# Convolved features turned by VectorE in 32x32 blocks instead of by TensorE, with two weights' rows in block order

**Profile.** How to read it: one execution, slowest core, us unless ns; L and a number is a source line. 1 busy time by engine, 2 the same in 40 slices (tenths; PEclk the granted TensorE clock), 3 DMA queues, 4 the chain that set the end, 5 groups by cost and what they waited for, 6 DMA issues and landing times.

```text
span 387.9 us, 6193 instructions
## 1 busy us (share of the span) xinstructions
PE 363.5 (94%) x2200; PEld 321.0 (83%) x2200; DVE 280.8 (72%) x495; ACT 149.6 (39%) x277; POOL 160.5 (41%) x140
## 2 busy tenths in 40 slices
PE   3999789897999999999999999999999996899996
PEld 2689678786898998989898998889898985797795
DVE  2858998876687948985788848994589747785343
ACT  4645754461325422642336321551244413431200
POOL 4486755875346305660447215730246025410000
PEclk9999999998999999999999999999999998999999
DMA  8838104010322112410340022110341003202101
GB/s 277 308 95 294 29 20 144 2 27 3 108 84 82 29 53 82 135 27 0 108 143 28 18 84 92 41 27 0 125 148 21 8 29 108 81 2 81 54 29 54
DMA packets 22642, 29.87 MB, mean 77 GB/s; under 512 B 2400, under 2 KB 12768, under 8 KB 22624
## 3 DMA queue, kind: packets, MB, share of 16 engines
q1 hardware_dynamic: 21872, 28.18, 22.5%
q10 hardware_dynamic: 752, 1.45, 1.1%
HBM read 19.13 MB, written 8.39 MB: 71 GB/s over the span
## 4 chain that ended last, share of the span: by engine, by line
PE 70%; DVE 2%; DMA 2%; ACT 1%; issue 1%; POOL 0%; SPq 0%
PE rows L401 9%; PE feat L401 8%; PE rows L403 8%; PE rows L402 8%; PE feat L402 8%; PE feat L403 8%; PE score L401 4%; PE score L403 4%; PE score L402 4%; PE aux L401 2%; PE aux L402 2%; PE aux L403 2%; PE aux L541 1%; DMA swap<-x 1%; PE score L456 1%
## 5 line engine op out<-in xcount | busy, mean ns | idle before, releaser
L1008 POOL TENSOR_TENSOR soft<-soft,smx 128x512 f32<-128x512 f32 x32 | 33.7, 1052 | 49.7 <-DVE smx L1230 49.5
L995 POOL TENSOR_TENSOR vdiag<-tmp,keep 128x1024 fp32r<-128x1024 f32 x8 | 15.8, 1971 | 88.6 <-PE aux L403 88.5
L767 ACT ACTIVATE soft<-soft 128x512 f32<-128x512 f32 x32 | 20.1, 630 | 66.5 <-POOL soft L1008 66.3
L1019 POOL TENSOR_TENSOR soft<-soft,srec 128x512 f32<-128x512 f32 x32 | 35.7, 1119 | 14.5 <-DVE srec L1237 14.2
L401 PE MATMUL feat<-y,wd 128*128 128x256 f32 x128 | 36.7, 287 | 0.0
L401 PE MATMUL feat<-c,wq 128*128 128x256 f32 x128 | 36.6, 286 | 0.0
L402 PE MATMUL feat<-y,wd 128*128 128x256 f32 x128 | 36.2, 283 | 0.0
L403 PE MATMUL feat<-y,wd 128*128 128x256 f32 x128 | 36.2, 283 | 0.0
L403 PE MATMUL feat<-c,wq 128*128 128x256 f32 x128 | 36.2, 283 | 0.0
L402 PE MATMUL feat<-c,wq 128*128 128x256 f32 x128 | 36.1, 282 | 0.0
L724 ACT ACTIVATE probsT<-soft 128x512 fp32r<-128x512 f32 x32 | 19.9, 631 | 23.7 <-DVE soft L1248 23.6
(11 more groups left out here) (236 smaller groups left out, 1133.2 us busy)
## 6 DMA issues: line engine op xcount, KB each, us to landing
xin<-swap SPq DMA_DIRECT2D x16, 256.0 KB, 2.5
x<-in_x SPq DMA_DIRECT2D x14, 256.0 KB, 2.6
swap<-x SPq DMA_DIRECT2D x14, 256.0 KB, 2.4
out<-x SPq DMA_DIRECT2D x14, 256.0 KB, 2.0
staging<-in_x SPq DMA_DIRECT2D x6, 512.0 KB, 4.4
kdiag<-kv_hl SPq DMA_DIRECT2D x60, 32.0 KB, 2.0
wq_raw<-in_wq SPq DMA_DIRECT2D x2, 512.0 KB, 8.5
wo_raw<-in_wo SPq DMA_DIRECT2D x2, 512.0 KB, 10.7
```

The costliest lines, as they stand in the source:

```text
L767: act.activation(soft[:, p, :], soft[:, p, :], ACT.Exp).then_inc(s_exp, 1)
L995: pool.tensor_tensor(vdiag[:, 0:2 * GB * 4 * HD].rearrange("p (n c d) -> p n c d", c=4, d=HD), vnat.rearrange("p (n e) -> p n e", e=2 * HD ...
L1008: pool.tensor_tensor(s, s, smx[:, p, :].unsqueeze(2).to_broadcast((P, 2 * HC, SEQ)), ALU.subtract).then_inc(s_sub, 1)
L1019: pool.tensor_tensor(s, s, srec[:, p, :].unsqueeze(2).to_broadcast((P, 2 * HC, SEQ)), ALU.mult).then_inc(s_norm, 1)
```

**Old kernel.**

- median of 3 runs: 390.12 us (387.92 to 391.19)
- profiled execution, its own time: 389.7 us
- its span: 387.9 us
- TensorE matmul busy: 363.5 us, 94%
- VectorE busy: 280.8 us, 72%
- ScalarE busy: 149.6 us, 39%
- GpSimd busy: 160.5 us, 41%
- mean granted TensorE clock: 0.991 of full

**Task.**

```python
# x: (64, 32, 512)
x = x + attention(mix(x, cond), Wq, Wkv, Wo)          # 32 heads of 16, one shared K and V
y = conv1d(x, weight, groups=4, taps=9) + (c @ c_weight.T)[:, :, None] + fside[None, :, None]
base  = einsum('bsi,oi->bso', y, W_org)
q     = y.mean(axis=1) @ Wq2.T                        # one vector a sequence
coef  = softmax(q @ keys.T / sqrt(128))               # 8 experts
h     = einsum('bsi,eir->bser', y, lora_down)         # rank 64
x = x + base + einsum('be,bser,ero->bso', coef, h, lora_up)
```

**Change tried.** VectorE turns the features with its own transpose, which turns each 32x32 block of 128x512 where it stands and does not move blocks between partition groups. After it, a partition group of 32 holds one phase of the columns rather than one quarter of the positions, so the rows of `wd` and `worg`, and the rows that the expert keys' product gives, are put in that order: each of the two weights is loaded by four transfers of 32 partitions in place of two of 128, and the expert product is 16 small matmuls in place of 4. ScalarE adds the context for both halves, VectorE for none. The order of some steps on VectorE and ScalarE changes with it.

```diff
+            def load_by_block(name):
+                rows = w_d[name].rearrange("(c l) (r n) -> r l c n", l=SEQ, r=PH)
+                for r in range(PH):
+                    sp.dma_start(raw[name][SEQ * r:SEQ * (r + 1)], rows[r]).then_inc(w_in[name][0], 16)
...
             def experts():
                 for t in range(PH):
-                    mm = pe.matmul(aux[:, 0, t * EXPERTS:(t + 1) * EXPERTS], kp("wq2")[:, t * P:(t + 1) * P],
-                                   kp("keysT"), start=True, stop=True)
+                    for r in range(PH):
+                        at = r * P + t * SEQ
+                        mm = pe.matmul(aux[SEQ * r:SEQ * (r + 1), 0, t * EXPERTS:(t + 1) * EXPERTS],
+                                       kp("wq2")[:, at:at + SEQ], kp("keysT"), start=True, stop=True)
...
-            def transpose_y(b, q):
-                pe.wait_ge(y_t[q], b + 1)
-                for m in range(4):
-                    mm = pe.transpose(ytbank[q][:, m * P:(m + 1) * P], tmp[:, q, m * P:(m + 1) * P], kp("ident"))
-                mm.then_inc(yt_mm, 1)
...
                 conv(b, 1)
-                transpose_y(b, 0)
                 queries(g + 1, 3)
-                transpose_y(b, 1)
...
-            def y_context(b):
-                act.wait_ge(y_mm, NQ * b + 1)
+            def y_context(b, q):
+                act.wait_ge(y_mm, NQ * b + q + 1)
+                if q == 1 and not is_last(b):
+                    act.wait_ge(v_ready, b + 2)
                 for m in range(4):
-                    last = act.activation(tmp[:, 0, m * P:(m + 1) * P], ybank[0][:, m * P:(m + 1) * P], ACT.Identity,
-                                          bias=ctxb[:, bass.ds(b * GB + m, 1)])
-                last.then_inc(y_t[0], 1)
+                    last = act.activation(tmp[:, q, m * P:(m + 1) * P], ybank[q][:, m * P:(m + 1) * P], ACT.Identity,
+                                          bias=ctxb[:, bass.ds(b * GB + 4 * q + m, 1)])
+                last.then_inc(y_t[q], 1)
...
-                y_context(b)
+                y_context(b, 0)
                 if more:
                     act.wait_ge(c1_mm, NQ * (g + 3))
                 probs_split(g, 0)
                 y_split(b, 0)
+                if more:
+                    c1_bias(g + 2, 0)
+                y_context(b, 1)
                 probs_split(g, 1)
                 y_split(b, 1)
                 if more:
-                    c1_bias(g + 2, 0)
                     c1_bias(g + 2, 1)
...
-            def y_context(b):
-                q = 1
-                dve.wait_ge(y_mm, NQ * b + q + 1)
-                if not is_last(b):
-                    dve.wait_ge(v_ready, b + 2)
-                dve.tensor_tensor(
-                    tmp[:, q, :].rearrange("p (b j) -> p b j", b=4), ybank[q].rearrange("p (b j) -> p b j", b=4),
-                    ctxb[:, bass.ds(b * GB + 4 * q, 4)].unsqueeze(2).to_broadcast((P, 4, P)), add)\
-                   .then_inc(y_t[q], 1)
+            def y_transpose(b, q):
+                dve.wait_ge(y_t[q], b + 1)
+                dve.transpose(ytbank[q], tmp[:, q, :]).then_inc(y_tr, 1)
...
                 s_total(g, 2)
+                y_transpose(b, 0)
                 s_transpose(g, 1, False)
-                y_context(b)
+                s_total(g, 3)
                 y_rest(b, 0)
-                s_total(g, 3)
+                y_transpose(b, 1)
                 y_rest(b, 1)
...
             s_total(g, 2)
-            y_context(b)
+            y_transpose(b, 0)
+            y_transpose(b, 1)
             s_shifted(g, 3, False)
             y_rest(b, 0)
...
-            y_context(g)
+            y_transpose(g, 0)
             out_residual(b, 0)
+            y_transpose(g, 1)
             y_rest(g, 0)
```

More of the change, by code:

```diff
@@ L60 @@
 WEIGHTS = ["wq", "wo", "wd", "worg", "wu"]
+BY_BLOCK = ["wd", "worg"]
 MLP_N = START_AT["sel"][0]
@@ L247, in build @@
         xph_hi, xph_lo = sem("xph_hi"), sem("xph_lo")
-        y_mm, y_t, yt_mm = sem("y_mm"), [sem(f"y_t{q}") for q in range(NQ)], sem("yt_mm")
+        y_mm, y_t, y_tr = sem("y_mm"), [sem(f"y_t{q}") for q in range(NQ)], sem("y_tr")
         y_sum, y_hi, y_lo = sem("y_sum"), sem("y_hi"), sem("y_lo")
@@ L333, in _ @@
             load_first_x(2)
-            load_weight("worg")
+            load_by_block("worg")
             sp.wait_ge(zeroed, 3)
@@ L341, in _ @@
                              kv_hl[src:src + HD, :, :].bitcast(F32)).then_inc(k_spread, 16)
-            load_weight("wd")
+            load_by_block("wd")
             for q in range(NQ):
@@ L707, in _ @@
             conv(g, 1)
[L708 to L711, removed]
+            lora_up(b, 1)
             base(g, 0)
@@ L730, in split_weight @@
             def split_weight(name, c):
-                act.wait_ge(w_in[name][c // 2], 16)
+                if name in BY_BLOCK:
+                    act.wait_ge(w_in[name][0], 16 * PH)
+                else:
+                    act.wait_ge(w_in[name][c // 2], 16)
                 copy(W[name][:, HI, c, :], raw[name][:, c, :]).then_inc(w_hi[name], 1)
@@ L782, in xph_split @@
                      xin[:, q * DIM:(q + 1) * DIM].rearrange("p (b j) -> p b j", b=4)).then_inc(xph_hi, 1)
-            def y_context(b):
-                act.wait_ge(y_mm, NQ * b + 1)
+            def y_context(b, q):
+                act.wait_ge(y_mm, NQ * b + q + 1)
+                if q == 1 and not is_last(b):
+                    act.wait_ge(v_ready, b + 2)
                 for m in range(4):
-                    last = act.activation(tmp[:, 0, m * P:(m + 1) * P], ybank[0][:, m * P:(m + 1) * P], ACT.Identity,
-                                          bias=ctxb[:, bass.ds(b * GB + m, 1)])
-                last.then_inc(y_t[0], 1)
+                    last = act.activation(tmp[:, q, m * P:(m + 1) * P], ybank[q][:, m * P:(m + 1) * P], ACT.Identity,
+                                          bias=ctxb[:, bass.ds(b * GB + 4 * q + m, 1)])
+                last.then_inc(y_t[q], 1)
             def y_split(b, q):
-                act.wait_ge(yt_mm, NQ * b + q + 1)
+                act.wait_ge(y_tr, NQ * b + q + 1)
                 copy(y_part(HI, q), yt_view(q)).then_inc(y_hi, 1)
@@ L941, in _ @@
             xph_split(g, 1)
-            y_context(g)
+            y_context(g, 0)
+            y_context(g, 1)
             y_split(g, 0)
@@ L1265, in attn_residual @@
                 dve.tensor_tensor(x1_of(b)[:, q, :], attn_row(b, q), x1_of(b)[:, q, :], add).then_inc(x1_add, 1)
-            def y_context(b):
-                q = 1
-                dve.wait_ge(y_mm, NQ * b + q + 1)
-                if not is_last(b):
-                    dve.wait_ge(v_ready, b + 2)
-                dve.tensor_tensor(
-                    tmp[:, q, :].rearrange("p (b j) -> p b j", b=4), ybank[q].rearrange("p (b j) -> p b j", b=4),
-                    ctxb[:, bass.ds(b * GB + 4 * q, 4)].unsqueeze(2).to_broadcast((P, 4, P)), add)\
-                   .then_inc(y_t[q], 1)
+            def y_transpose(b, q):
+                dve.wait_ge(y_t[q], b + 1)
+                dve.transpose(ytbank[q], tmp[:, q, :]).then_inc(y_tr, 1)
             def y_rest(b, q):
-                dve.wait_ge(yt_mm, NQ * b + q + 1)
+                dve.wait_ge(y_tr, NQ * b + q + 1)
                 dve.wait_ge(y_hi, NQ * b + q + 1)
@@ L1329, in hidden @@
                 dve.wait_ge(co_dve, CO * (b + 1))
-                dve.wait_ge(yt_mm, NQ * b + k + 1)
+                dve.wait_ge(y_tr, NQ * b + k + 1)
                 dve.tensor_tensor(
```

**Outcome.** The kernel now needs 0.66% more time.

| | before | after |
|---|---|---|
| median | 390.12 us (387.92 to 391.71, 19 runs) | 393.08 us (390.02 to 395.59, 19 runs) |
| ratio to before | 1 | 1.0066, 95% interval 1.0039 to 1.0093 |
| profiled execution, its span | 387.9 us | 391.6 us |
| TensorE busy | 363.5 us | 358.3 us |
| VectorE, ScalarE busy | 280.8, 149.6 us | 284.5, 156.9 us |

The account below looks back on a forecast made before the run. TensorE was taken to bound the kernel; 7 us of removed transposes alone would give 383 us, but waits for VectorE cancel them in steady groups, and the small end terms sum to no change, a little longer: 390.3 us, range 387.5 to 393.3.

Parts of the forecast that it names:

- no change as the likeliest case: Whole kernel: time within 1% of before, chance 0.74; faster by over 1% 0.15, slower by over 1% 0.11.
- the removed transposes would bring nothing in a steady stage: Steady group, base product: all 0.87 us taken off TensorE becomes a wait for VectorE; no gain, give or take 0.2 us.
- six stages could be counted as one: Repeated groups: one steady group's timeline, gaining nothing within 0.2 us, stands for all; a late second context loses 0.7 us in each of six.
- VectorE would cost 0.9 us in the last-but-one stage by standing behind the second context: Last group but one: VectorE waits for the second context before its last scores, which costs 0.9 us.
- Twelve more small products at the start: Start of the kernel: twelve more small products may lose 0.3 us.
- The hidden product was to come 0.3 us later: Steady group: VectorE's hidden product comes some 0.3 us later; the up product had about 0.3 us to spare.
- The last stage, from which 0.2 us was hoped: Last group: it gains 0.2 us.

**Why the prediction was right where it was, and wrong where it was.**

The forecast was 390.3 us, in a range of 387.5 to 393.3, with no change as the likeliest case; 393.08 us was measured, 0.66% longer, inside the range but 2.8 us from the centre.

**The main cause of the outcome.** In the last-but-one stage ScalarE adds the context of the second half before it splits the first half, and VectorE turns the second half before it takes the first half's remainder. TensorE's base product of the first half, which needs nothing of the second, then waits 2.5 us in place of 1.0, and behind that wait TensorE's clock can fall to half. Reordering these few steps alone brought 390.39 us, ratio 0.9999 (0.9979 to 1.0019), against 1.0066 for the change. Among executions with the same mean granted clock (0.991) the changed kernel is 1.5 us above the kernel before (391.45 against 389.94 us). Its median over all executions lies another 1.6 us higher, as 8 of its 19 ran at a mean clock of 0.982 or 0.983, and none of 47 of the kernel before. With the wait filled by matmuls that nobody needs none of 9 did; but the median fell only from 393.08 to 392.29 us, within intervals that overlap, so how much of the 3 us is the clock behind this wait stays open.

**That the removed transposes would bring nothing in a steady stage: right in kind.** The forecast took 0.87 us of work off TensorE in each stage (7 us in all), and let VectorE's chain of turns, totals and remainders turn all of it into a wait before the base product, give or take 0.2 us. Both sizes were too large: TensorE's busy time fell by 0.61 us in a steady stage (42.90 to 42.29 us) and by 5.2 us in all, and the wait was 0.51 us. Three of the four steady stages became 0.10 us shorter, the first of them 0.43. The cause is shown by what followed. Taking the remainder ahead of a total removed this wait and brought one as long before the up product, and the stage took 43.0 us. With both orders changed and VectorE's sums shortened, VectorE was busy for 0.67 us less in a stage and the stage fell by 0.64, to 42.3 us, with TensorE busy throughout. Before the change TensorE was busy for 42.90 of 42.90 us and set the stage; after it, it waits for VectorE. The relief was not tried on the changed kernel alone, and in the kernel before it failed to arrive, since a later product on VectorE took 1.39 us in place of 0.45.

**That six stages could be counted as one: the step that failed first.** The forecast read one steady stage and took it for six. In stage 1 VectorE is late for another reason: a remainder takes 2.5 us there instead of 0.69, since GpSimd is busy, and then a turn waits for GpSimd. The total moved ahead of the remainder therefore delays the base product in full, the wait is 2.5 us, and the stage grew by 0.63 us, with one stretch of half clock in it before and after. Stage 6 has no mixing product, so TensorE reaches the base product earlier, waits 1.3 us, and the stage grew by 0.64 us. Together they take back more than the 0.73 us that stages 2 to 5 gained.

**That VectorE would cost 0.9 us in the last-but-one stage by standing behind the second context: right, but without the clock.** Two executions with the same order of that stretch, whose clock stayed full behind the wait (in one of them the wait was filled with matmuls), needed 50.05 us from the opening of that stage to the first convolution matmul of the last one, against 49.21 before: 0.84 us more. The profiled execution of the changed kernel needed 52.81 us: it had a longer half-clock stretch after an earlier wait (324 to 331 us of the span, before 325 to 329) and another from 337.6 to 341 us. The forecast had no term for TensorE's clock, although the trace of before already showed half clock behind a wait of 3.1 us in this stage. That the time stayed inside the range is in part luck: the clock's part was not in the sum.

**That the clock can fall after idle time.** In the profiled execution TensorE was idle for 2.5 us, its granted clock then went to 0.5, the lower of its two levels, 1.2 GHz, and matmuls of 512 columns took 0.63 us in place of 0.39. The Trainium skill, TensorE: Matmul & The Clock Gate, section What's actually happening, says that half the clock pulses are held back when the engine has been idle; the trace agrees, with 0.50 from 338 to 341 us, and 1.00 there once the idle time was filled. It does not happen each time: with only two steps of the repeated stage swapped, TensorE waited 2.54 us at the same place and its clock stayed at 1.00 behind it.

**Smaller terms.** Twelve more small products at the start were to cost 0.3 us; the 32 recorded instructions of the new form are busy for 0.44 us in all, the 8 of the old for 0.95, so there is no loss. The hidden product was to come 0.3 us later with about 0.3 to spare; counted from the stage's opening it moved from 34.11 to 34.15 us and TensorE did not wait there. The last stage, from which 0.2 us was hoped, gave nothing: from its first convolution matmul to TensorE's last matmul it took 25.9 to 26.0 us in the six executions with the change, and 25.6 and 25.8 us in two without it.

**What to carry to other kernels.**

Work moved from a full engine to one that is nearly full is not saved: test it by relieving the second engine and see whether the first one's saving appears, and check in the trace that the relief arrived: here, in one kernel of two, an overlap with GpSimd took it back. Cost every stage that differs from the repeated one by itself, the first, the last and any that lacks a step, as a slack that one stage has is missing in the next. And when a change removes work from TensorE just where it waits, add to the sum what its clock may do behind the longer wait. Finishing the first half before starting the second on every engine of the chain was the cheap cure in the last-but-one stage; in the repeated stage, where VectorE had no slack, the same idea on VectorE only moved the wait.

**What the runs showed of the hardware.**

VectorE's transpose of 128x512 float32 in 32x32 blocks from SBUF into PSUM took 0.69 to 0.73 us, as much as from SBUF to SBUF (0.65 to 0.71).

Four ScalarE steps of 128x128, each with a bias per partition, took 1.12 to 1.14 us, where one plain step over 128x512 takes 0.63: here a context that differs in each 128 columns cost 0.5 us more on ScalarE than a copy.

GpSimd can hold VectorE up. In stage 1 VectorE's remainder with two inputs in SBUF started at 65.25 us and took 2.50 us, not 0.69, while GpSimd's 1.97 us operation ran from 65.22; in the repeated stage of the kernel with the first half's remainder ahead of the fourth total a product took 0.70 in place of 0.43 us for an overlap of 0.42 us; and with the sums ahead of it shortened, the same product of the kernel before took 1.39 in place of 0.45 us, with 1.11 us of GpSimd's operation still to run. The Trainium skill, SBUF — State Buffer, section SBUF: two separate sides, says that such a VectorE operation and GpSimd share a pair of ports as a lock for a whole instruction, not as shared bandwidth; the traces agree, as VectorE's excess, 1.81, 0.27 and 0.94 us, is in each case 0.13 to 0.17 us less than the time that GpSimd's operation still had to run, 1.94, 0.42 and 1.11 us.
